# Routed experts of a macaron block: a slot table by products of one-hot rows, and gathers by token

## What was changed

The scatters, the table in HBM and its clearing are gone, and so is `gi`. The normalised rows, now 256 values without the extra columns, are stored to HBM in token order (`zput`, eight stores of 512 KB). For each of the 64 groups of 128 choices, VectorE makes two one-hot matrices by comparison, one over the 42 columns of the slot table (7 experts x 6) and one over its rows, and GpSimd and VectorE multiply the first with four quantities (the token's high part, its low part, and the gate's high and low parts); three of these four products are GpSimd's. TensorE sums the 64 products of the two into one PSUM bank (`tb`), and from the sum VectorE makes the gates and the token numbers of all slots (`tab`). Groups go in bunches of four, one bunch every one or two slots of the list, with three buffers in the room of `FH[0]`. Each expert then fetches its rows with six gathers by token number.

```diff
-        "down": {"dn": 1}, "yo": {"yo": 4, "yod": 2}, "gi": {"gi": 1}, "sca": {"sca": 96}, "rst": {"xz": 16},
+        "down": {"dn": 1}, "yo": {"yo": 4, "yod": 2}, "sca": {"sca": 96}, "zput": {"zo": 16},
...
-    AWAY, ZEROS = 9999.0, 10
+    AWAY, BUNCH = 9999.0, 4
...
-        self.Z = c.place("Z", [128, NT, ROW])
+        self.Z = c.place("Z", [128, NT, D])
...
+        wide, room = 168 * self.BUNCH + 88, self.FH[0][:, :, :, :].rearrange("p x c t -> p (x c t)")
+        self.OA = [cut(room, wide * k, wide) for k in range(3)]
+        self.OB = [cut(room, wide * 3 + 128 * self.BUNCH * k, self.BUNCH, 128) for k in range(3)]
+        self.OE = cut(room, wide * 3 + 384 * self.BUNCH, self.BUNCH, 42)
...
+            slots[s0 + 1].append(("zput", n, h))
...
-        for k in range(8):
-            slots[36 + k].append(("scat", n, k))
-        slots[44] += [("xr", n, 0), ("xr", n, 1)]
+        bunches = 64 // self.BUNCH
+        for k in range(bunches):
+            slots[36 + k + k // 2].append(("ob", n, k))
+            slots[38 + k + k // 2].append(("tb", n, k))
+        slots[39 + bunches + bunches // 2] += [("tab", n), ("xr", n, 0)]
+        slots[42 + bunches + bunches // 2].append(("xr", n, 1))
...
+        elif k == "tb":
+            b = it[2]
+            if b == 0:
+                w.wait_ge(*p.at("ad", ("pos", n)))
+            w.wait_ge(*p.at("og", ("ob", n, b)))
+            w.wait_ge(*p.at("ob", ("ob", n, b)))
+            for m in range(self.BUNCH):
+                ins = e.matmul(c.bank(3, 256), self.OB[b % 3][:, m, :], self.OA[b % 3][:, 168 * m:168 * m + 256],
+                               start=b + m == 0, stop=(b + 1) * self.BUNCH + m == 63 + self.BUNCH,
+                               skip_group_check=True)
+            ins.then_inc(*p.one("tb"))
...
+    def one_hots(self, e, w, b):
+        p, n, k = self.c.p, self.call, self.BUNCH
+        ms = slice(k * b, k * b + k)
+        w.wait_ge(*p.at("up", ("up", n, 7, 1)))
+        if b >= 3:
+            w.wait_ge(*p.at("tb", ("tb", n, b - 3)))
+        if b:
+            w.wait_ge(*p.at("og", ("ob", n, b - 1)))
         w.wait_ge(*p.mine())
...
+        wide = lambda v, m: v[:, ms].unsqueeze(2).broadcast_to([128, k, m])
+        e.tensor_tensor(self.OE, self.IO42.unsqueeze(1).broadcast_to([128, k, 42]), wide(self.EC, 42),
+                        ALU.is_equal).then_inc(*p.one("oe"))
+        one = p.mine()
+        e.tensor_tensor(self.OB[b % 3], self.IO128.unsqueeze(1).broadcast_to([128, k, 128]), wide(self.PT, 128),
+                        ALU.is_equal).then_inc(*p.one("dv"))
+        w.wait_ge(*one)
+        e.tensor_scalar(cut(self.OA[b % 3], 0, k, 4, 42)[:, :, 1, :], self.OE, self.LO, None,
+                        ALU.mult).then_inc(*p.one("ob"))
...
-        elif k == "scat":
-            w.wait_ge(*p.at("rows", ("pos", n)))
-            w.wait_ge(*p.at("xz", ("zero", n, self.ZEROS - 1) if self.first else ("rst", n)))
-            for m in range(8 * it[2], 8 * it[2] + 8):
-                e.indirect_dma_start(
-                    out=c.XE, out_offset=bass.IndirectOffsetOnAxis(ap=c.ROWS.bitcast(U32)[:, m:m + 1], axis=0),
-                    in_=self.Z[:, m % NT, :], in_offset=None, bounds_check=E0 * CAP0 - 1,
-                    oob_is_err=False).then_inc(*p.dma("scat"))
+        elif k == "ob":
+            b, m = it[2], self.BUNCH
+            w.wait_ge(*p.at("gl", ("pos", n)))
+            w.wait_ge(*p.at("oe", ("ob", n, b)))
+            to = cut(self.OA[b % 3], 0, m, 4, 42)
+            for x, v in ((0, self.HI), (2, self.GH.bitcast(F32)), (3, self.GL)):
+                ins = e.tensor_tensor(to[:, :, x, :], self.OE.bitcast(F32),
+                                      v[:, m * b:m * b + m].unsqueeze(2).broadcast_to([128, m, 42]), ALU.mult)
+                ins.then_inc(*p.one("og" if x == 3 else "po"))
...
-            e.dma_start(self.XR[e_ % 2][0:122], c.XE[e_ * CAP0:(e_ + 1) * CAP0, :].rearrange(
-                "(p t) d -> p t d", t=6)).then_inc(*p.dma(f"xr{e_ % 2}"))
+            for t in range(6):
+                s = 6 * e_ + t
+                e.indirect_dma_start(
+                    out=self.XR[e_ % 2][0:SLOTS, t, :], out_offset=None, in_=c.XZ,
+                    in_offset=bass.IndirectOffsetOnAxis(ap=self.IG.bitcast(U32)[0:SLOTS, s:s + 1], axis=0),
+                ).then_inc(*p.dma(f"xr{e_ % 2}"))
...
+        elif k == "zput":
+            h = it[2]
+            w.wait_ge(*p.at("z", ("norm", n, 4 * h, 4 * h + 4) if h < 2 else ("norm", n, 4 * h + 2, 4 * h + 4)))
+            e.dma_start(c.XZ.rearrange("(i p) d -> p i d", p=128)[:, 4 * h:4 * h + 4, :],
+                        self.Z[:, 4 * h:4 * h + 4, :]).then_inc(*p.dma("zo"))
```

More of the change, by code:

```diff
@@ L14 @@
 T, NT, D, FF = 4096, 32, 256, 1024
-E0, CAP0 = 7, 732
-ROW = 272
+E0, CAP0, SLOTS = 7, 732, 122
 LOW, HIGH = 16512, 229344
@@ L114, in __init__ @@
         self.GB = self.sm(2, 2)
-        self.ROWS = self.sm(64)
         self.GT = self.sm(2, NT)
@@ L121, in __init__ @@
         self.PS = ctx.enter_context(nc.psum_tensor("PS", [128, 8, 512], F32))
-        self.XE = nc.dram_tensor("xe_scratch", (E0 * CAP0, ROW), F32, kind="Internal").ap()
+        self.XZ = nc.dram_tensor("xz_scratch", (T, D), F32, kind="Internal").ap()
         self.XA = nc.dram_tensor("xa_scratch", (T, D), F32, kind="Internal").ap()
@@ L259, in __init__ @@
         self.AUX = c.place("AUX", [128, 512])
-        RT = c.place("RT", [128, 2568])
+        RT = c.place("RT", [128, 2744])
         self.WRR = c.place("WRR", [128, 2, 2, 8], F32R)
+        wide, room = 168 * self.BUNCH + 88, self.FH[0][:, :, :, :].rearrange("p x c t -> p (x c t)")
+        self.OA = [cut(room, wide * k, wide) for k in range(3)]
+        self.OB = [cut(room, wide * 3 + 128 * self.BUNCH * k, self.BUNCH, 128) for k in range(3)]
+        self.OE = cut(room, wide * 3 + 384 * self.BUNCH, self.BUNCH, 42)
         self.WST = c.place("WST", [128, 2, 1536], at=HIGH - 12288)
@@ L269, in __init__ @@
         self.OH, self.TOT, self.SC = cut(RT, 968, 2, NT, 8), cut(RT, 1480, 64, 8), cut(RT, 1992, 64, 8)
[L270 to L275, removed]
+        self.PP, self.KP, self.TT, self.PT, self.EC, self.GL = (cut(RT, 1480 + 64 * k, 64) for k in range(6))
+        self.GH = cut(RT, 1864, 64).bitcast(F32R)
+        self.TAB = cut(RT, 968, 4, 42)
+        self.GATE, self.IG, self.IS, self.TK, self.EM = (cut(RT, 1136 + 42 * k, 42) for k in range(5))
+        self.HI, self.IO128, self.IO42, self.LO = cut(RT, 2504, 64), cut(RT, 2568, 128), cut(RT, 2696, 42), cut(RT, 2738, 1)
         zf = self.Z[:, :, :].rearrange("p i d -> p (i d)")
@@ L278, in __init__ @@
             "p (x c t) -> p x c t", x=2, c=2) for k in range(2)]
-        self.XR = [zf[:, 1632 * k:1632 * k + 1632].rearrange("p (t d) -> p t d", d=ROW) for k in range(2)]
-        self.YO = [zf[:, 3264 + 1536 * k:4800 + 1536 * k].rearrange("p (t d) -> p t d", d=D) for k in range(2)]
+        self.XR = [zf[:, 1536 * k:1536 * k + 1536].rearrange("p (t d) -> p t d", d=D) for k in range(2)]
+        self.YO = [zf[:, 3072 + 1536 * k:4608 + 1536 * k].rearrange("p (t d) -> p t d", d=D) for k in range(2)]
         self.units = ([(None, u, (0, 1)) for u in range(3)] + [(None, 3, (0,))] + [(e_, None, (0, 1)) for e_ in range(E0)] +
@@ L290, in __init__ @@
             self.same_half.update(zip(mine[1:], mine))
-        uses = [it for it in self.items if it[0] in ("tp", "lg", "lt", "tot", "pos", "xt")]
+        uses = [it for it in self.items if it[0] in ("tp", "lg", "lt", "tot", "pos", "tab", "xt")]
         self.bank_before = dict(zip(uses[1:], uses))
@@ L296, in __init__ @@
             counts = dict(self.COUNTS.get(it[0], {}))
[L297 to L300, removed]
             if it[0] == "ld":
@@ L303, in __init__ @@
             if it[0] == "xr":
-                counts[f"xr{it[2] % 2}"] = 16
+                counts[f"xr{it[2] % 2}"] = 96
             if it[0] == "xs":
@@ L345, in order @@
         slots[35].append(("pos", n))
-        for k in range(8):
-            slots[36 + k].append(("scat", n, k))
-        slots[44] += [("xr", n, 0), ("xr", n, 1)]
-        slots[50].append(("xput", n, 7))
[L350 to L354, removed]
+        bunches = 64 // self.BUNCH
[4 more added lines that the diff above has]
+        slots[42 + bunches + bunches // 2].append(("xr", n, 1))
+        slots[50].append(("xput", n, 7))
+        for h in range(2):
+            slots[1 + 3 * h].append(("zput", n, h))
         last = len(self.units) - 1
@@ L362, in order @@
                 elif ui == 3 and 2 <= j < 6:
-                    sl[2] = [("xt", n, 0, j - 2)] + ([("gi", n, 0)] if j == 5 else [])
+                    sl[2] = [("xt", n, 0, j - 2)]
                 elif e_ is not None and e_ + 1 < E0 and 3 <= j < 7:
-                    sl[1] = [("xt", n, e_ + 1, j - 3)] + ([("gi", n, e_ + 1)] if j == 6 else [])
+                    sl[1] = [("xt", n, e_ + 1, j - 3)]
                 for h in hs:
@@ L559, in act @@
```

(103 more changed lines are left out.)

## The computation

```python
Tn = Bx * Sx
h = _layernorm(x, ln_g, ln_b).reshape(Tn, D)
logits = h @ Wr
top_vals, top_idx = jax.lax.top_k(logits, TOP_K)          # TOP_K = 2
gates = jax.nn.softmax(top_vals, axis=-1)
idx = top_idx.T.reshape(-1)                               # all first choices, then all second ones
gat = gates.T.reshape(-1)
tok = jnp.tile(jnp.arange(Tn), TOP_K)
onehot = jax.nn.one_hot(idx, E_ROUTED, dtype=jnp.int32)   # E_ROUTED = 7
pos = jnp.sum(jnp.cumsum(onehot, axis=0) * onehot, axis=-1) - 1
keep = pos < CAPACITY                                     # CAPACITY = 732
pos_c = jnp.where(keep, pos, CAPACITY)
xe = jnp.zeros((E_ROUTED, CAPACITY, D), h.dtype).at[idx, pos_c].set(h[tok], mode='drop')
a = jnp.einsum('ecd,edf->ecf', xe, W1)
b = jnp.einsum('ecd,edf->ecf', xe, W3)
ye = jnp.einsum('ecf,efd->ecd', jax.nn.silu(a) * b, W2)
...
out_slots = out_slots * (gat * keep.astype(gat.dtype))[:, None]
routed = jnp.zeros((Tn, D), h.dtype).at[tok].add(out_slots)
shared = jax.nn.silu(h @ W1s) * (h @ W3s) @ W2s
out = routed + SHARED_SCALE * shared
...
x = x + 0.5 * _L0_ffn_ref(_layernorm(x, axis=-1), ...)    # sublayer 1
x = x + _L0_attn_ref(_layernorm(x, axis=-1), ...)
x = x + 0.5 * _L0_ffn_ref(_layernorm(x, axis=-1), ...)    # sublayer 3
...                                                       # sublayers 4 to 6
```

## Where the time went without the edit

| | |
|---|---|
| median of 3 runs | 3097.24 us (3095.99 to 3099.28) |
| span of the profiled execution | 3091.8 us |
| TensorE busy | 2813.3 us, 91% of the span |
| VectorE busy | 1800.4 us, 58% |
| ScalarE busy | 1647.8 us, 53% |
| GpSimd busy | 579.6 us, 19% |
| chain that ended last | TensorE 71%, VectorE 15%, issue 7%, ScalarE 5%, DMA 2% |
| moved by DMA | 287.26 MB, 93 GB/s over the span |

### Its profile

One profiled execution on the slowest core, in us unless ns is written; L12 is line 12 of the kernel. 1 busy time (PEld: TensorE's weight loads), 2 busy tenths in 40 slices (PEclk: granted clock), 3 DMA queues, 4 the chain that ended last, 5 costly groups with the idle time before them and its releaser, 6 DMA issues.

```text
span 3091.8 us, 53220 instructions
## 1 busy us (share of the span) xinstructions
PE 2813.3 (91%) x21621; PEld 2179.9 (71%) x21621; DVE 1800.4 (58%) x3688; ACT 1647.8 (53%) x2483; POOL 579.6 (19%) x537
## 2 busy tenths in 40 slices
PE   8948999998899989569999996998899999997898
PEld 6737999997677767459999983997433434433798
DVE  7613555556887776335555557786544364435776
ACT  4413455543443444224545441776688777893676
POOL 0071012122000000620121226454100000001343
PEclk9978999999999999779999998999899999998999
DMA  5122334233000011223343343675442242423575
GB/s 178 55 93 67 107 82 107 75 84 99 2 2 23 3 32 45 100 61 101 82 95 83 82 140 98 192 205 147 100 117 50 56 119 58 111 49 111 153 205 148
DMA packets 241732, 287.26 MB, mean 93 GB/s; under 512 B 31115, under 2 KB 218727, under 8 KB 241487
## 3 DMA queue, kind: packets, MB, share of 16 engines
q1 hardware_dynamic: 205054, 226.01, 25.1%
q0 software_dynamic: 34848, 56.28, 8.8%
q10 hardware_dynamic: 1584, 1.57, 0.2%
HBM read 204.75 MB, written 87.93 MB: 95 GB/s over the span
## 4 chain that ended last, share of the span: by engine, by line
PE 71%; DVE 15%; issue 7%; ACT 5%; DMA 2%; POOL 0%; DVEq 0%; POOLq 0%; SPq 0%; ACTq 0%
PE PS L161 16%; PE PS L162 15%; PE PS L163 15%; PE PS L2893 14%; PE PS L991 6%; DVE SM L186 1%; ACT FW L520 1%; DVE FW L598 1%; ACT Z L563 1%; DVE SM L1366 1%; PE PS L471 1%; DVE PROD L590 1%; PE PS L2985 1%; ACT GL L2185 1%; DVE FW L2208 0%
## 5 line engine op out<-in xcount | busy, mean ns | idle before, releaser
L161 PE MATMUL PS<-FH,FW 128*128 128x366 f32 (+1 forms) x1408 | 509.1, 362 | 67.6 <-issue 59.4
L3042 ACT ACTIVATE P<-PS 128x1024 f32<-128x1024 f32 x512 | 487.6, 1042 | 105.7 <-PE PS L2893 103.4
L162 PE MATMUL PS<-FH,FW 128*128 128x366 f32 (+1 forms) x1408 | 501.2, 356 | 12.8 <-issue 12.6
L163 PE MATMUL PS<-FH,FW 128*128 128x366 f32 (+1 forms) x1408 | 498.8, 354 | 13.4 <-issue 13.3
L514 ACT ACTIVATE FHH<-PROD 128x366 fp32r<-128x366 f32 (+1 forms) x352 | 195.3, 555 | 536.5 <-DVE PROD L590 526.5
L590 DVE TENSOR_TENSOR PROD<-SIL,PS 128x366 f32<-128x366 f32 (+1 forms) x352 | 206.9, 588 | 276.3 <-PE PS L163 194.4
L161 PE MATMUL PS<-FW,FHH 128*122 128x256 f32 (+1 forms) x1184 | 340.2, 287 | 7.8 <-issue 6.3
L163 PE MATMUL PS<-FW,FHH 128*122 128x256 f32 (+1 forms) x1184 | 334.8, 283 | 9.7 <-issue 9.7
L162 PE MATMUL PS<-FW,FHH 128*122 128x256 f32 (+1 forms) x1184 | 335.5, 283 | 8.5 <-issue 8.5
L593 DVE TENSOR_TENSOR FHH<-PROD,FHH 128x366 fp32r<-128x366 f32 (+1 forms) x352 | 210.0, 597 | 218.8 <-ACT FHH L514 210.0
L161 PEld LDWEIGHTS PS<-FH,FW 128*128 128x128 f32 x1408 | 266.8, 190 | 95.6 <-issue 66.1
(11 more groups left out here) (455 smaller groups left out, 5568.4 us busy)
## 6 DMA issues: line engine op xcount, KB each, us to landing
WS<-L_ffn_w_dram SPq DMA_DIRECT2D x256, 256.0 KB
WST<-L_ffn_W_dram SPq DMA_DIRECT2D x168, 256.0 KB
S<-parts_scratch SPq DMA_DIRECT2D x60, 384.0 KB, 7.7
parts_scratch<-PT SPq DMA_DIRECT2D x28, 512.0 KB, 4.3
Z<-xe_scratch POOLq DMA_DIRECT2D x14, 777.8 KB, 7.5
WST<-L_ffn_W1s_dram SPq DMA_DIRECT2D x40, 256.0 KB
WST<-L_ffn_W3s_dram SPq DMA_DIRECT2D x40, 256.0 KB
WST<-L_ffn_W2s_dram SPq DMA_DIRECT2D x40, 256.0 KB
```

The costliest lines, as they stand in the source:

```text
L161: e.matmul(o, lh, rh, start=start, stop=False, skip_group_check=True)
L162: e.matmul(o, ll, rh, start=False, stop=False, skip_group_check=True)
L163: return e.matmul(o, lh, rl, start=False, stop=stop, skip_group_check=True)
L3042: e.activation(self.PR[K % 3][:, 2 * jj:2 * jj + 2, :].rearrange("p a b -> p (a b)"), c.pair(2 * ((2 * K + jj) % 3)), ACT.Exp, scale=0.25) ...
```

## On the chip

The kernel now needs 3.3% less time.

The kernel after takes 2994.76 us (median of four runs, 2994.33 to 2996.83) against 3096.61 us for the kernel before (median of four runs, 3092.33 to 3099.28; the spans of the two profiles are 2993.2 and 3091.8 us). The ratio is 0.9674, with a 95% interval of 0.966 to 0.9688: 102 us less. The forecast was 3011 us, in a range of 2975 to 3052.

The account below looks back on a forecast made before the run. The prediction took the kernel to be bound by TensorE stalling while GpSimd's 64 scatters run back to back in each call. Its sum was 3097 - 124 + 2 * (8 + 7 + 4) = 3011 us, range 2975 to 3052 us.

Parts of the forecast that it names:

- Some 62 us are lost per call while the scatters run: First routed-expert block, 64 back-to-back GpSimd scatters: TensorE hardly moves, losing about 62 us per call, 124 us in all.
- Short bursts of indirect transfers pass, as the scatter-adds in the expert stage do: Expert stage: six scatter-adds per expert do not disturb it, so short bursts should pass; twelve gathers may cost 4 us per call.
- The strongest way to a slower kernel, 84 gathers stalling as 128 scatters did: Gathers stall engines, giving back 81 us; lockstep bunches add 40 us per call: 3150 us; slower by over 0.2% given 0.05.
- The scatters hold up instruction and weight fetches: During the scatters TensorE, VectorE and ScalarE fall silent, read as held-up instruction and weight fetches; about 62 us per call.
- The change gives back 19 us per call: 8 for the products, 7 for waits on their operands, 4 for the first twelve gathers: Added per call: 64 TensorE products 8 us, TensorE waiting for the VectorE and GpSimd chain 7 us, twelve gathers 4 us.
- VectorE takes 1.15 us per group of four one-hot matrices, GpSimd 1.5: Per bunch, VectorE compares and multiplies 848 elements in 1.15 us, 18 us per call; GpSimd's three products take 1.5 us.

## Afterwards

### Why the prediction was right, and where it was not

The main cause of the 102 us: the kernel before issued 64 indirect transfers (scatters to rows given by a table) per call from GpSimd in one unbroken run of 85 us, and from some way into such a run until a few microseconds after it TensorE, ScalarE and VectorE nearly stop. The change issues its indirect transfers in sixes and twelves, with longer pauses between, and the stop is gone. That is shown by runs on the kernel after: with 64 scatters per call put back as an unbroken run, of which nobody reads the result, it took 3094.45 us with rows within bounds and 3096.60 us with all rows out of bounds, against 2994.76 us without; with 64 small gathers as a run, 3102.83 us; with the 64 scatters in bursts of nine, 3000.70 us. The opposite test, the kernel before with its own scatters spread out, was not made.

Point by point:

- *Some 62 us are lost per call while the scatters run.* Right in size. The net gain is 50 us per call, from the start of the first expert; with the 10 us that the change gives back (below) the loss was 60.
- *Short bursts of indirect transfers pass, as the scatter-adds in the expert stage do.* Right: in bursts the 64 added scatters cost some 6 us where the run cost 100, and the stretch from 400 to 500 us of the kernel after carries both gathers and scatter-adds with TensorE busy 99.28 us. It decided the case, and it was in part luck: the kernel before showed rows of six that pass and a run of 64 that does not, and nothing on the twelve that the change needed. The strongest way to a slower kernel, 84 gathers stalling as 128 scatters did, failed on it; it would probably have held if the gathers had been issued as a run, as the run of small gathers did.
- *The scatters hold up instruction and weight fetches.* The step that failed; the forecast time did not rest on it, since the loss was taken from the trace and the scatters go whatever held the engines up. For the weights: in the kernel before, those issued at 162 us had all been moved by 172 us, TensorE had ended its last matmul by 178.2 us, and ScalarE, idle since 172.57 us, began to cast them at 186.26 us. With all scatters out of bounds the stop was as long at 1 GB/s of traffic, so there it was not congestion on the DMA engines. For instructions: between 176 and 256 us no block of instructions was moved in the kernel before, against seven in the kernel after in the same 80 us. A stopped engine asks for none, and ScalarE at 186.26 us and TensorE at 194.64 us went on although the last block had been moved by 175 us, so a missing block is not what they had waited for. The queues in those 80 us (queue, kind: packets, MB, share of the 16 engines), first of the kernel before, then of the kernel after:

```profile
q0 software_dynamic: 2736, 4.93, 20.7%
q1 hardware_dynamic: 1344, 1.31, 4.9%
```

```profile
q1 hardware_dynamic: 4848, 4.72, 18.6%
q0 software_dynamic: 1187, 0.50, 2.8%
q8 instruction: 4, 0.07, 0.4%
q14 instruction: 3, 0.02, 0.1%
```

- The Trainium skill, "Runtime: NRT & Kernel Launch", section "Instruction fetch mechanics", says that an engine's instructions come in blocks of 16 KiB by a DMA queue of its own. The page of the profile agrees on the size for queue 8 (171 packets, 2.80 MB in the kernel before); on queue 14 a packet is half as large (75 packets, 0.61 MB).
- What the engines waited for instead shows in the trace's records of signals, the semaphore updates by which one engine releases another. The weight casts and the activations of the up products each wait for a signal of TensorE's matmuls. In both calls of the kernel after, every recorded one of these comes within 0.02 us of the end of a matmul that gives it. In the kernel before, the cast at 186.26 us began 0.08 us after its signal, and the last matmul that gives it had ended at 174.05 us, 12 us before the signal; the activation at 193.99 us began 0.02 us after its signal, 16 us after the last of its matmuls; and TensorE's own gap ended 0.05 us after that activation. With the run out of bounds put into the kernel after, the lag grew along the run: 0.6 us behind a matmul that ended at 304.5 us, 2.1 us at 311.9 us, 18 us at 318.7 us. With the scatters in bursts, which together with the kernel's own transfers make rows of up to 21, it was at most 1.7 us, at the ends of these rows, and gone within some 2 us. So TensorE's signals came late, the more so the longer the run went on.
- What holds those signals up is open: the profile models the ends of matmuls and lacks some of the signals, so it does not tell a late matmul from a late signal. Nor do they explain why TensorE's own instructions come one at a time later in the stop, with over 2 us of idle time before most matmuls from 207 to 243 us of the kernel before. Whether the recording of the profile has a part in the stop was not tried.
- *The change gives back 19 us per call: 8 for the products, 7 for waits on their operands, 4 for the first twelve gathers.* The term that was mis-sized. The products cost 6 to 7 us (made twice, they took 12.4 us of span more for the two calls). The waits were 7.0 us for both calls, 3.5 each. The gathers cost nothing that shows: while they go out TensorE is busy throughout, as these windows of the kernel after show (microseconds; busy us and instructions of TensorE's matmuls, its weight loads, VectorE, ScalarE and GpSimd; granted clock, DMA share, GB/s).

```profile
240.00:260.00 20.00, 20.00 (x115) 17.62 (x114) 10.92 (x21) 7.31 (x11) 13.32 (x8) 1.00 0.34 89
260.00:280.00 20.00, 20.00 (x123) 17.65 (x122) 10.80 (x14) 8.73 (x12) 7.91 (x5) 1.00 0.56 160
```

- That makes about 10 us in place of 19, 18 us for two calls, and 3011 - 18 = 2993 us is the measured time within 2 us.
- *VectorE takes 1.15 us per group of four one-hot matrices, GpSimd 1.5.* Both too low: 333 + 685 + 512 ns = 1.53 us, and 3 x 624 ns = 1.87 us. GpSimd's part is on the path at the start: TensorE waited for it 2.50 us before the first four products and 1.47 us before the next four of the first call. These are among the 7.0 us above, so the forecast of the waits was too high even so.

### What to carry to other kernels

Look for stretches in which the busiest engine is idle "on issue" while GpSimd issues indirect transfers back to back: on this kernel 64 in a row cost 50 to 60 us per call, and the same number in bursts of nine, up to 21 in a row with the kernel's own, cost some 3 us. Before replacing such a run by other work, try to spread it where its readers allow; in the kernel before, whose experts wait for all 64 scatters, that was not tried. Whether it is scatters or gathers, how many bytes they move and whether their rows are dropped made little difference here (3094 to 3103 us). What replaces it may be cheap even if it adds instructions on every engine, as the one-hot products did at some 10 us per call, as long as each engine has room in that stage.

### What the runs showed of the hardware

- An unbroken run of indirect transfers, one about every 1.28 us, stops the other engines with a delay: in the first call of the kernel before TensorE stopped at 178 us, 21 us after the first scatter (156.7 us); with a run out of bounds put behind the first twelve gathers it stopped at 324.5 us, 55 us after the first added scatter (269.6 us) and 80 us after the first of those gathers (244.7 us). Rows of up to 21 transfers in 37.4 us passed without a stop, so the length of the row alone does not set the delay; what does was not tried.
- In a run TensorE's signals to ScalarE came later and later: in the first call with the run out of bounds 0.6, 2.1 and 18 us behind matmuls that ended at 304.5, 311.9 and 318.7 us. In the kernel after none of those recorded came over 0.02 us behind its matmul.
- The stop comes at any traffic seen here, even at 1 GB/s. The granted clock in it was 0.50 to 0.65 in windows of 20 us, 0.50 being the lower of TensorE's two levels (1.2 GHz). The engine had fallen idle before the clock fell: in the kernel before the last matmul ended at 178.2 us, and the clock was 1.00 from 175 to 180 us and 0.78 from 180 to 185 us.
- A gather of 122 rows of 1 KB keeps GpSimd 1748 ns in the mean, where a scatter of 128 rows of 1088 bytes took 1028 ns and a gather of 128 rows of 256 bytes, in the run that was put in, 1078 ns.
